# A Mamba, attention and FFN decoder layer on 8 cores: VectorE's and GpSimd's first diagonals in turn, no early filling products, loads on two queues, and attention and w2's sum at other slots

### Which function is being tuned?

```python
proj = einsum('blh,eh->bel', x, Win); hs, gate = proj[:, :512], proj[:, 512:]
hs = silu(causal_conv(hs, Wconv, K=4) + bconv)
ssm = einsum('bdl,pd->blp', hs, Wx); dt_in, Bm, Cm = split(ssm, [128, 16, 16])
dt = softplus(einsum('blr,dr->bld', dt_in, Wdt) + bdt)
for t in range(L):                     # 512 channels, 16 states each
    h = exp(A * dt[t]) * h + dt[t] * Bm[t] * hs[t]
    y[t] = sum_n(h * Cm[t])
x = layernorm(x + ((y + hs * D) * silu(gate)) @ Wout.T)
q, k = ctx @ Wq.T + bq, ctx @ Wk.T + bk
x = layernorm(x + x @ softmax(q @ k.T).T)
x = layernorm(x + bitlinear(silu(bitlinear(x, W1)), W2))   # W1 1024x256, W2 256x1024; weights
                                       # rounded to -1, 0, 1 times mean(|w|), activations to 8 bits
```

### What does the change do?

- GpSimd's `B_diagonals` waits for both halves of VectorE's `first_B_diagonals`, which it did not before. VectorE makes the first half right behind `read_bcT`, ahead of the second `dt_times_hs`.
- `bc_transpose` stands ahead of the last two `dt_proj`. The filling products `hs` (3) and `loop` (5) are gone; the fill `acc` has 10 products and not 8.
- `vec` is loaded on SyncE's queue as its second load; `win3` and `wx` go to ScalarE's queue, behind `win0`. `ident` and `wdt` stand ahead of w1's first half.
- Two of w1's absolute sums stand in the loop (slots 3 and 4) and not one; VectorE adds the four parts (`total_w1`), and TensorE makes one product of them and not four.
- The attention matrix is transposed with products of 128 columns and no centring matrix. ScalarE reads it with a sum of each row, and GpSimd subtracts the mean (`centre_G`, slot 23). The maximum is negated in its own reduction. `ex`, `srec`, `diag_srec`, `attT`, `wsum2`, `zT0` and w2's sums have other slots.

The diff, without the declarations of tiles and semaphores:

```diff
@@ -71,7 +71,7 @@
     ["dt1", "y1", "y3"],
     ["bcR", "y0", "y2", "acc0"],
     ["dt0", "gate", "energy", "vT", "acc1"],
-    ["dt2", "uT1", "uT2", "qk", "wsum1", "zT0", "wsum2", "attT", "zT1", "zT2", "wg", "zT3", "qT", "down"],
+    ["dt2", "uT1", "uT2", "qk", "wsum1", "wsum2", "attT", "zT0", "zT1", "zT2", "wg", "zT3", "qT", "down"],
 ]
 BANK = {name: bank for bank, names in enumerate(BANK_USES) for name in names}
 TURN = {name: turn for names in BANK_USES for turn, name in enumerate(names)}
@@ -95,19 +95,19 @@
 Y_AT = {s: [step for step in range(STEPS) if step + y_lag(step) == s] for s in SLOTS}
 
 PE_AT = {"vG": STEPS + 1, "v": STEPS + 2, "gate": 3, "uT2": 6, "qk": 8, "energy": 11, "wsum1": 12,
-         "zT": {19: 0, 25: 1, 28: 2}, "wsum2": 20, "attT": 22, "add_z": {22: 0, 27: 1, 30: 2}, "wg": 31}
-ACT_AT = {"gate": 5, "uT2": 7, "qk": 9, "zT": {20: 0, 26: 1, 29: 2}, "ex": 15, "attT": 23, "w2_abs": {11: 0, 14: 1},
-          "scale": {17: 0, 21: 1}}
-DVE_AT = {"u3": 2, "w1_abs": 3, "g2": 7, "energy": 12, "nmax": 13, "w_mean": {14: 0, 22: 1}, "w_inverse": {15: 0, 23: 1},
-          "srec": 18, "z": {16: 0, 21: 1, 27: 2}, "vT": STEPS - 1}
-POOL_AT = {"diag_srec": 19}
+         "wsum2": 17, "attT": 21, "zT": {23: 0, 25: 1, 28: 2}, "add_z": {25: 0, 27: 1, 30: 2}, "wg": 31}
+ACT_AT = {"gate": 5, "uT2": 7, "qk": 9, "zT": {24: 0, 26: 1, 29: 2}, "ex": 14, "attT": 22, "w2_abs": {12: 0, 15: 1},
+          "scale": {17: 0, 20: 1}}
+DVE_AT = {"u3": 2, "w1_abs": {3: 2, 4: 3}, "g2": 7, "energy": 12, "w_total": 5, "w_mean": {14: 0, 18: 1},
+          "w_inverse": {15: 0, 19: 1}, "srec": 17, "z": {16: 0, 21: 1, 27: 2}, "vT": STEPS - 1}
+POOL_AT = {"diag_srec": 17, "G": 23}
 POOL_LEAD = 3
 LOW_PAIRS = 1
 HIGH_PAIRS = 7
 W1_PIECES, W2_PIECES, SIGN_PIECES, SCALE_PIECES = 4, 2, 2, 4
 
 WARM_UP = 8
-FILL = {"hs": 3, "loop": 5, "acc": 8, "up": 12}
+FILL = {"acc": 10, "up": 12}
 
 
 def decoder_layer(nc, xT_d, win_d, vec_d, ident_d, wx_d, wing_d, wbc_d, wdt_d, ctxT_d, wqk_d, wnat_d, woutT_d,
@@ -292,14 +295,13 @@
                 sp.dma_start(dst, src).then_inc(ld[name], 16)
 
             load("xT", xT[:, :, :], xT_d)
-            load("win3", win[:, 3, :, :], win_d[:, 3, :, :])
+            load("vec", vec[:, :], vec_d)
             load("win1", win[:, 1, :, :], win_d[:, 1, :, :])
             load("win2", win[:, 2, :, :], win_d[:, 2, :, :])
-            load("wx", wx[:, :, :], wx_d)
             load("wbc", wbc[:, :, :], wbc_d)
+            load("ident", ident[:, :], ident_d)
+            load("wdt", wdt[:, :], wdt_d)
             load("w1a", w1f[:, 0:HK * F // 2], w1_d[:, 0:HK * F // 2])
-            load("wdt", wdt[:, :], wdt_d)
-            load("ident", ident[:, :], ident_d)
             load("w1b", w1f[:, HK * F // 2:], w1_d[:, HK * F // 2:])
             load("wing", wing[:, :, :], wing_d)
             load("ctxT", ctxT[:, :], ctxT_d)
@@ -417,20 +419,21 @@
                 mm.then_inc(full(name), 1)
 
             def att_transpose():
-                pe.wait_ge(cident_ready, 1)
                 pe.wait_ge(diag_srec_ready, 1)
                 wait_free(pe, "attT")
-                for n in range(HK):
-                    out = bank("attT")[:, n * H:(n + 1) * H]
-                    nc.tensor.matmul(out, ident[:, :], cident[:, n, :], start=True, stop=False, skip_group_check=True)
-                    for t in range(HK):
-                        mm = nc.tensor.matmul(out, ex[:, t, n * P:(n + 1) * P], diag_srec[:, t, :], start=False,
-                                              stop=(t == HK - 1), skip_group_check=True)
+                for t in range(HK):
+                    for n in range(HK):
+                        at = n * H + t * P
+                        if n == t:
+                            nc.tensor.matmul(bank("attT")[:, at:at + P], ident[:, :], ident[:, :], start=True, stop=False,
+                                             skip_group_check=True)
+                        mm = nc.tensor.matmul(bank("attT")[:, at:at + P], ex[:, t, n * P:(n + 1) * P], diag_srec[:, t, :],
+                                              start=(n != t), stop=True, skip_group_check=True)
                 mm.then_inc(full("attT"), 1)
 
             def wout_G():
 
-                wait_read(pe, "attT")
+                pe.wait_ge(G_ready, HK)
                 pe.wait_ge(ld["wnat"], 16)
                 wait_free(pe, "wg")
                 for k in range(HK):
@@ -440,11 +443,15 @@
             def sum_weights(i):
 
                 name = f"wsum{i + 1}"
-                lo, hi = ((0, W1_PIECES), (W1_PIECES, W1_PIECES + W2_PIECES))[i]
-                pe.wait_ge(wabs_ready[i], hi - lo)
                 wait_free(pe, name)
-                for j in range(lo, hi):
-                    mm = nc.tensor.matmul(bank(name)[:, 0:1], ones[:, 0:P], wsum[:, j:j + 1], start=(j == lo), stop=(j == hi - 1))
+                if i == 0:
+                    pe.wait_ge(w1_total_ready, 1)
+                    sums = [w1total[:, 0:1]]
+                else:
+                    pe.wait_ge(wabs_ready[1], W2_PIECES)
+                    sums = [wsum[:, W1_PIECES + j:W1_PIECES + j + 1] for j in range(W2_PIECES)]
+                for j, part in enumerate(sums):
+                    mm = nc.tensor.matmul(bank(name)[:, 0:1], ones[:, 0:P], part, start=(j == 0), stop=(j == len(sums) - 1))
                 mm.then_inc(full(name), 1)
 
             def input_terms(step):
@@ -490,14 +497,8 @@
 
                 if task == "acc":
                     pe.wait_ge(h_ready, STEPS)
-                name = {"hs": "dt1", "loop": "y1", "acc": "q2T1", "up": "q2T1"}[task]
-                if task in ("hs", "loop"):
-                    wait_free(pe, name)
-                    for _ in range(FILL[task]):
-                        nc.tensor.matmul(bank(name)[:, 0:P], ones[:, 0:P], ones[:, 0:P], start=True, stop=True)
-                else:
-                    for _ in range(FILL[task]):
-                        nc.tensor.matmul(bank(name), identb[:, :], ones[:, :].bitcast(BF16), start=True, stop=True)
+                for _ in range(FILL[task]):
+                    nc.tensor.matmul(bank("q2T1"), identb[:, :], ones[:, :].bitcast(BF16), start=True, stop=True)
 
             def acc_vG():
 
@@ -580,19 +581,19 @@
                 proj(c)
             dt_input(0)
             bc_input(0)
-            fill("hs")
             dt_input(1)
             bc_input(1)
             for i in range(DC - 2, DC):
                 dt_input(i)
             for i in range(DC - 2, DC):
                 bc_input(i)
-            for c in range(DC):
-                dt_proj(c)
+            dt_proj(0)
+            dt_proj(1)
             bc_transpose()
+            dt_proj(2)
+            dt_proj(3)
             u_transpose(0)
             u_transpose(1)
-            fill("loop")
             for s in SLOTS:
                 if s in PE_STEPS:
                     input_terms(s)
@@ -708,7 +709,10 @@
 
             def read_att():
                 wait_full(act, "attT")
-                nc.scalar.copy(G[:, :, :].rearrange("p n m -> p (n m)"), bank("attT")).then_inc(read("attT"), 1)
+                for n in range(HK):
+                    a = nc.scalar.activation(att[:, n, :], bank("attT")[:, n * H:(n + 1) * H], ACT.Identity,
+                                             accum_out=gsum[:, n:n + 1])
+                a.then_inc(read("attT"), 1)
 
             def read_wg():
                 wait_full(act, "wg")
@@ -795,8 +799,9 @@
                                      bank("q2T1").bitcast(I16)[:, 0:(hi - lo) * M], ACT.Copy,
                                      bias=-OFFSET).then_inc(read("q2T1"), 1)
 
-            nc.scalar.dma_start(vec[:, :], vec_d).then_inc(ld["vec"], 16)
             nc.scalar.dma_start(win[:, 0, :, :], win_d[:, 0, :, :]).then_inc(ld["win0"], 16)
+            nc.scalar.dma_start(win[:, 3, :, :], win_d[:, 3, :, :]).then_inc(ld["win3"], 16)
+            nc.scalar.dma_start(wx[:, :, :], wx_d).then_inc(ld["wx"], 16)
             act.wait_ge(ld["vec"], 16)
             nc.scalar.activation(negA[:, :], vec[:, V_ALOG:V_ALOG + DC * N], ACT.Exp).then_inc(expA_ready, 1)
             nc.scalar.preload_act_table_set("silu_and_others")
@@ -863,8 +868,6 @@
                 nc.gpsimd.memset(epst[:, :], EPS)
                 nc.gpsimd.memset(nround[:, :], -ROUND)
                 nc.gpsimd.memset(decay[:, :, :, 0:1], 0.0).then_inc(tiles_ready, 1)
-                nc.gpsimd.memset(cident[:, :, :], -1.0 / H)
-
             def taps3():
 
                 pool.wait_ge(raw3_ready, 1)
@@ -886,13 +889,10 @@
                     a = nc.gpsimd.tensor_scalar(diag_D[:, c, :], ident[:, :], vec[:, V_D + c:V_D + c + 1], 1.0,
                                                 ALU.mult, ALU.mult)
                 a.then_inc(const_ready, 1)
-                for t in range(HK):
-                    a = nc.gpsimd.tensor_scalar(cident[:, t, t * P:(t + 1) * P], ident[:, :], 1.0, -1.0 / H, ALU.mult, ALU.add)
```

(57 more changed lines are left out.)

### Where does the old version spend its time?

The page is one execution under the profiler, slowest core; times in us unless marked ns, Lnnn a source line. Parts: engine busy times, 40 slices in busy tenths (PEclk is TensorE's granted clock), DMA queues, the critical chain, the costliest instruction groups (busy, mean ns, idle before and its releaser), DMA issues.

```text
span 85.7 us, 1196 instructions; the slowest of 8 cores (82.6 to 85.7 us)
## 1 busy us (share of the span) xinstructions
PE 73.4 (86%) x376; PEld 57.3 (67%) x376; DVE 62.4 (73%) x98; ACT 57.5 (67%) x119; POOL 45.5 (53%) x68
## 2 busy tenths in 40 slices
PE   4959969998379999999999999799999987789700
PEld 4947835477168679888998898698898954233500
DVE  1000669378997999999999999936999963749270
ACT  2372185689991076999999998039939952699630
POOL 3000279507995439756877868992659648001000
PEclk9999999999956999999999999999999999999998
DMA  2959996000499990000000000000000000000001
GB/s 16 287 173 338 274 235 229 0 5 0 66 274 311 397 349 18 4 0 0 4 0 0 4 8 0 0 0 0 0 0 0 0 0 8 0 0 0 0 0 61
DMA packets 3354, 6.56 MB, mean 76 GB/s; under 512 B 514, under 2 KB 1940, under 8 KB 3220
## 3 DMA queue, kind: packets, MB, share of 16 engines
q1 hardware_dynamic: 3060, 6.30, 23.9%
q10 hardware_dynamic: 288, 0.18, 0.7%
HBM read 6.34 MB, written 0.14 MB: 76 GB/s over the span
## 4 chain that ended last, share of the span: by engine, by line
PE 48%; ACT 24%; DVE 15%; DMA 5%; issue 4%; ACTq 0%; DVEq 0%
PE bank L465 17%; ACT decay L755 10%; PE bank L341 6%; DMA win<-in_win 5%; PE bank L485 4%; DVE h L1069 4%; DVE diag_B L1014 4%; PE bank L359 3%; ACT w2q L722 2%; PE bank L368 2%; PE bank L427 2%; PE bank L349 2%; PE bank L529 2%; ACT dt L680 2%; DVE hmax L1132 2%
## 5 line engine op out<-in xcount | busy, mean ns | idle before, releaser
L1069 DVE TENSOR_TENSOR_SCAN h<-decay,bank 128x512 f32<-128x512 f32 x28 | 32.5, 1200 | 3.0 <-PE bank L465 2.9
L465 PE MATMUL bank<-diag_B,uT 128*128 128x256 f32 x112 | 30.0, 398 | 2.2 <-DVE diag_B L1014 2.2
L924 POOL TENSOR_TENSOR hc<-h,Cb 128x256 f32<-128x256 f32 x31 | 24.3, 791 | 12.0 <-DVE h L1069 6.7
L755 ACT ACTIVATE decay<-dt,negA 128x255 f32<-128x255 f32 x64 | 26.8, 496 | 0.0
L465 PEld LDWEIGHTS bank<-diag_B,uT 128*128 128x128 f32 x112 | 20.7, 200 | 5.3 <-DVE diag_B L1014 1.6
L485 PE MATMUL bank<-ident,hc 128*128 128x128 f32 x64 | 11.6, 273 | 0.0
L485 PEld LDWEIGHTS bank<-ident,hc 128*128 128x128 f32 x64 | 8.5, 141 | 2.3 <-DVE hc L1090 0.2
L898 POOL TENSOR_TENSOR diag_B<-ident,bc 128x512 f32<-128x512 f32 x6 | 6.2, 1072 | 3.7 <-DVE bc L1008 3.7
L979 DVE SCALAR_TENSOR_TENSOR conv<-bank,vec,conv 128x255 f32<-128x255 f32 (+2 forms) x9 | 4.2, 481 | 5.3 <-ACT conv L652 5.1
L341 PE MATMUL bank<-xT,win 128*128 128x256 f32 x16 | 5.7, 537 | 0.9 <-DMA win<-in_win 0.9
L873 POOL TENSOR_SCALAR tap<-raw,vec 128x255 f32<-128x255 f32 (+2 forms) x3 | 1.4, 485 | 8.7 <-ACT raw L666 8.7
(11 more groups left out here) (133 smaller groups left out, 108.1 us busy)
## 6 DMA issues: line engine op xcount, KB each, us to landing
w1f<-in_w SPq DMA_DIRECT2D x2, 512.0 KB, 7.3
w2f<-in_w SPq DMA_DIRECT2D x1, 1024.0 KB, 10.7
Cb<-c_rows SPq DMA_DIRECT2D x1, 768.0 KB, 7.8
wing<-in_wing SPq DMA_DIRECT2D x1, 512.0 KB, 9.2
win<-in_win SPq DMA_DIRECT2D x3, 128.0 KB, 4.2
woutT<-in_woutT SPq DMA_DIRECT2D x1, 384.0 KB, 9.3
xT<-in_xT SPq DMA_DIRECT2D x1, 256.0 KB, 3.3
wx<-in_wx SPq DMA_DIRECT2D x1, 256.0 KB, 6.1
```

The costliest lines, as they stand in the source:

```text
L465: mm = nc.tensor.matmul(inputs(step).rearrange("p (j t) -> p j t", j=2)[:, :, half * M:(half + 1) * M], uT[:, c, half, :], diag_B[:, half, ...
L755: a = nc.scalar.activation(decay[:, step % DECAY_RING, j, 1:T], dt[:, c, 1:T], ACT.Exp, scale=negA[:, i:i + 1])
L924: nc.gpsimd.tensor_tensor(hc[:, step % HC_RING, :, :], h[:, step % H_RING, :, M:T], Cb[:, n:n + 2, :], ALU.mult).then_inc(hc_ready, 1)
L1069: nc.vector.tensor_tensor_scan(h[:, step % H_RING, :, :].rearrange("p j t -> p (j t)"), decay[:, step % DECAY_RING, :, :].rearrange("p j t ...
```

### How fast was the old version?

| what | value |
|---|---|
| timed runs | 86.52 and 94.07 us (median 90.3) |
| the profiled execution | 87.49 us, span of its slowest core 85.7 us |
| spans of the 8 cores | 82.6 to 85.7 us |
| busy: PE, DVE, ACT, POOL | 73.4, 62.4, 57.5, 45.5 us |
| chain that ended last, by engine | PE 48%, ACT 24%, DVE 15%, DMA 5%, issue 4% |

### What was expected?

It took VectorE's first diagonals to bound the loop's start and TensorE to be the tighter engine later. 3.2 + 0.8 + 0.3 - 0.3 = 4.0 us off 87.49 us gave 83.5 us, between 81.5 and 86.3.

### Faster or slower?

Change in run time: -8.1%.

| | before | after |
|---|---|---|
| timed runs, median | 87.75 us (10 runs, 86.52 to 94.07) | 81.57 us (11 runs, 79.53 to 87.75) |
| ratio of the undisturbed runs | | 0.919, 95% interval 0.912 to 0.927 |
| span of the slowest core in the profile | 85.7 us | 77.9 us |
| the profiled execution | 87.49 us | 80.85 us |

The five that are left have a median of 80.44 us. These are 7.1 us less than the 87.56 us of before.

The account below looks back on a forecast made before the run.

Parts of the forecast that it names:

- The step on the start of the loop: Start of the loop: VectorE's four first diagonals, with GpSimd held back, take about 0.8 us; first scan 3.2 us sooner.
- The step on the loop: Later loop, TensorE tighter: half-width attention products gain 0.8 us; VectorE's added sum and GpSimd's mean subtraction lose 0.3 us.
- The step on the loads: Loads before the loop: the earlier first weights give perhaps 0.3 us.
- The way to a slower kernel: Without filling products TensorE's clock falls sooner, input terms and C products bind the loop; about 88 us; slower by over 2%: 0.10.

### Why was the prediction right in direction and too small?

**The main cause.** The kernel became 7.1 us faster (87.56 to 80.44 us, ratio 0.919 with the interval 0.912 to 0.927), while 4.0 us and 83.5 us were forecast; 80.44 lies below the forecast range of 81.5 to 86.3. Two causes carry it. VectorE's first diagonals no longer run against GpSimd's: on the slowest core the first scan comes 3.1 us sooner behind the copy of dtin (the input of the projection that gives dt), and with GpSimd's wait for VectorE's diagonals alone undone the kernel took 83.52 us. And VectorE no longer waits in the loop: the loop fell from 43.95 to 40.87 us on the slowest core, and with attention and w2's sum alone undone it went back to 43.77 us and the kernel to 82.85 us. The new order of loads adds 1.0 us; undone alone, 81.48 us. Each undone by itself, the three cost 3.1, 2.4 and 1.0 us, 6.5 of 7.1 us together.

**The step on the start of the loop held.** It said that the diagonals are slow because both engines work at once, that four of them would take about 0.8 us alone, and that the first scan would come 3.2 us sooner, bound by ScalarE's decays. They took 0.95 us for 3.65, and the scan came 3.10 us sooner behind dtin, 1.0 us behind the first decay. With GpSimd released early again, so that it makes its diagonals at once with VectorE, they took 3.0 us and the scan came 2.3 us later. That is the mean of the eight cores, of 2.8 us that the change brings in the mean; the other 0.5 us, from the other moves at the start, were not tried alone. The step left out two effects. The slow diagonals also leave TensorE idle, and its granted clock falls behind it: in the kernel with GpSimd released early the loops of the four cores with such a fall take 1.1 to 2.4 us more than those of the other four. And GpSimd's diagonals now run beside the first scans: at full clock that kernel's loop is 0.5 us shorter than the changed kernel's, 40.34 and 40.88 us. The Trainium skill, "SBUF — State Buffer", section "Who interferes with whom", says that a VectorE instruction with two inputs in SBUF contends with a GpSimd instruction that reads SBUF, and that one in a two-port mode contends with GpSimd too, where whoever issues first blocks the other for the whole instruction. The traces agree on VectorE's side: a diagonal of 0.28 us took 1.08 us beside GpSimd's products, which take 1.04 us each. GpSimd's took 1.04 us with VectorE's diagonals beside them and 1.04 to 1.22 us without, so no slowing of GpSimd by VectorE's diagonals is seen.

**The step on the loop failed.** It read TensorE as the tighter engine, busy 17.38 of 18 us between 50 and 68 us where VectorE was busy 15.49, credited 0.8 us for attention products of half the width, and took 0.3 us off for VectorE's sum and GpSimd's subtraction: 0.5 us in all. The loop gained 3.08. TensorE's busy share was the wrong thing to price: 2.24 of the 2.5 us in which VectorE idled there are one wait. VectorE had 40.9 us of work in the loop before and after, as the cast and the negation that left it (0.90 us) about offset the absolute sum that came in (0.65 us) and a slower scan (0.33 us); the term to price was its idle time, 3.0 us before and none after. Up to 0.6 us of it hung on the granted clock: loops of before without the fall took 43.35 us. The rest was one stall of 2.24 us and a short one. The stall had two parts, and only one was in the forecast. With the old products (six of 256 columns, 2.8 us) in the new slots the loop was 1.3 us longer, so the 1.3 us saved on them count in full and not at 0.8. With the new products (1.54 us) in the old slots it was 1.65 us longer. The attention products stood behind w2's sum in the same bank, which VectorE frees only in its slot 22, so TensorE idled before them (1.33 us in that kernel) and gave up its lead on the scans: VectorE idles some 0.9 us more there. Another 0.41 us of the 1.65 is one scan of 1.61 us that takes 1.20 in the changed kernel, with its cause open. The forecast had no term for the order.

**The step on the loads was too small.** It gave the earlier first weights 0.3 us. On the slowest core dtin came 1.58 us sooner, and with the old loads the kernel took 1.0 us more. The gain is not an earlier landing on every core: on five cores of before dtin came at 13.28 to 14.72 us, no later than in after (13.94 to 14.82). On the other three it came at 16.07 to 16.40. There the first projection starts 0.7 to 0.9 us behind the warm-up products (16 product instructions on ones, ahead of the first weights), and then its 16 product instructions take 5.6 to 5.8 us together instead of 3.7. With the old loads 6 of 16 traced cores take 5.2 us or more for them, with the new ones none of 48 takes more than 5.0. The slowest of eight sets the time, so a slow start that only some cores have counts in full.

**How much of the 7.1 us is the slow core of before.** Of fourteen later executions of the kernel before, eight took 87.56 to 87.94 us, each with some core of 85.8 to 86.1 us, and five took 85.11 to 86.22 us, with no core above 84.4. Against the median of these five, 85.59 us, the changed kernel's 80.44 is 5.1 us faster, and the changed kernel with its early filling products back, which takes the same time, has a ratio of 0.937 there. So about 2 of the 7.1 us hang on some core being slow. In the one trace of before the slow cores are the three with the slow first products (84.6 to 85.7 us); that they are the same in the executions without a trace is likely and not shown.

**The way to a slower kernel did not come.** It held that without its filling products TensorE's clock would fall sooner. No core of after shows the fall in the loop, and with the filling products back the kernel took 80.49 us with the same loop of 40.9 us. The fall came with the waits for slow diagonals: on five of eight cores of before, which had the fills, and on four of eight with GpSimd released early, which had none. GpSimd's later diagonals, 1.07 us each, kept up as forecast.

Not tried alone are B's sooner transpose, the moved cast and sum of w1, and the two more fills in the tail. The stretch that holds those fills did not change (16.5 us in both), and 0.6 us of the gain are left for all of them and for the scatter of the executions.

### What carries over to other kernels?

Where one engine's steps set the pace of a loop, compare its work in the loop with the loop's length; the idle rest is what can be won, and each part of it has an address in the waits. Ahead of a long block on a feeding engine, look for a shared bank whose reader has a late slot on the pacing engine: the feeder stands still first and then spends its lead. With eight cores and a maximum, read the spread of the first weights too, since a slow start on some cores is the time of all. And before a gain is called that of the kernel, look at how many executions have such a core: here about 2 of 7.1 us hang on it.

### What did the runs show of the hardware?

The row of the granted clock does not show every slow stretch of TensorE. On core 1 of before it stands at 1.00 from 1 to 12 us, and yet the first nine product instructions of 256 columns take 634 ns there (the first 767), where other cores have 379. In the kernel with GpSimd's diagonals released early, 634 ns is what products of 256 columns take where the row shows 0.50 (13 of them on core 2, from 21.6 us on), and 379 ns where it shows 1.00. The three slow cores of before had waited 0.7 to 0.9 us for their first weights. Others waited 0.6, 0.7 or 1.58 us and ran fast, so the wait alone does not decide it, and what does stays open. The Trainium skill, "TensorE: Matmul & The Clock Gate", section "HAM oscillation — how this bites in real kernels", describes products that start at the lower clock after a wait for a DMA. The 634 ns fit that, the granted-clock row does not show it, and no run here isolates it.

In the kernel with GpSimd's diagonals released early the row does show a fall, and cores of one program and one execution differ: four fall to half behind waits of 1.7 and 0.4 to 0.95 us for VectorE, and four stay at full clock behind waits of 1.7 and 0.95 us. What decides for a core stays open. With eight cores some core had it every time: in each of that kernel's five executions the lowest mean granted clock of a core is 0.956 to 0.974, and in the five undisturbed ones of the changed kernel it is 0.981 or more.
